# Steps of a segment sum taken from both ends, edge values multiplied into the one-hots of every fourth group

## Chip, cores and metric

The kernel runs on one core of one Trainium2 chip. The metric is the device time of one execution in microseconds (us), the median of several runs. An engine is named as the profile names it: PE is TensorE's matmul and PEld its weight load, DVE is VectorE, ACT ScalarE, POOL GpSimd, SP SyncE.

## The reference

A graph of 3125 nodes (256 features each) and 100000 weighted edges, sorted by destination, goes through one attention layer and one expert layer. What bears on the change is the attention:

```python
q, k, v = linear(x, wq, bq), linear(x, wk, bk), linear(x, wv, bv)
scores = jnp.sum(q[dst] * k[src], axis=-1) * scale
scores = scores + (edge_weight[:, None] @ we + be)[:, 0]
exp_s = jnp.exp(scores - segment_max(scores, dst)[dst])
attn = exp_s / segment_sum(exp_s, dst)[dst]
out = segment_sum(v[src] * attn[:, None], dst)
```

Then come two layer norms with a feed-forward part between them, and 32 experts, one for each node.

## The kernel before

The kernel does not gather by edge. It builds a dense table `adj` in DRAM, destination by source, whose entry is the sum of exp(edge term) over the edges of that pair; the attention that follows multiplies exp(q k) by rows of this table. The stages are: node projections with the edges prepared beside them (to about 137 us), the loop that builds `adj` (to about 745 us), attention over 25 tiles of 125 nodes (to about 1360 us), feed-forward, and experts.

**The loop.** Edges come in 392 spans of 256. Destinations come in 625 windows of 5 nodes; five nodes by 25 source tiles are 125 rows. A step is one pair of span and window that can meet, in order, so that step s has either the next span or the next window after step s-1. There are 1024 steps (`SLOTS`), two to a group, 512 groups; 16 groups are one turn, the first and the last turn are written out and 30 run in a hardware loop (`turns`, L424). One step is two chunks of 128 edges, so a group has four chunks (`GC`). For each chunk, a one-hot matrix X (128 edges x 125 rows, 1 where the row is the edge's) is multiplied by a matrix Y (128 edges x 128 columns, the edge's value in the column of its source). Per group:

- PE, `distances` (L1478): one matmul 128x512 in bf16 gives (column - source)^2 - 1 for four chunks, three groups ahead.
- ACT, `columns` (L827 to 835): four relus of 128x128 turn it into Y. The scale of each is a column of `nval_tab`, minus the edge's value, so that relu gives the value where the distance is 0, and 0 elsewhere.
- DVE and POOL, `one_hot` (L1125) and `pool_one_hots` (L654): X for four chunks, three groups ahead. DVE makes two chunks with one TENSOR_TENSOR of 128x250 (L1130), POOL the other two with a TENSOR_SCALAR each (L667), except in groups 3 and 7 of every eight (`OWN`), where DVE makes all four with two TENSOR_TENSORs.
- PE, `product` (L1484): four fp32 matmuls of 128x128, two chunks summed into one step's 125x128 result. It waits for `y_ready`, `x_ready` and, where POOL has a part, `pool_x_ready`.
- DVE, `sums` (L1140): each step's result is added to the one before it, times 1 if the window is the same and 0 if it is new (`keep_tab`, a column per step), into a ring `stage` of eight groups. All 1024 steps are one chain (L1157): step 1 of a group waits for step 0 on the semaphore `sum_ord`, and step 0 waits for step 1 of the group before on `sums_ready`:

```python
prev = stage[0:TILE, r, k - 1, :] if k else stage[0:TILE, (r - 1) % RING, GROUP - 1, :]
ins = V_.scalar_tensor_tensor(stage[0:TILE, r, k, :], prev,
                              keep_tab[0:TILE, bass.ds(g * GROUP + k, 1)], ps, ALU.mult, ALU.add)
```

- SP, `put` (L543): every two groups, two DMAs store 250 KB of `stage` into `adj`; every eight groups, three load the next `dist_rows`.

The order of DVE's instructions in the loop is written by hand: wait for the products of group g, then for k = 0 and 1 the sum of step k and the one-hot part k of group g+3. Instructions of one engine run in order; operands that depend on the loop's counter take a register instruction of DVE's queue.

**Before and after the loop.** DVE makes the tables while PE and ACT run the node projections (`skewed`, L357): `step_col` holds the step numbers, `cnt` the span of each step, `wcnt` (L1086 to 1090) the last step of each window, which PE spreads into the row numbers (`row_numbers`, L1432, called at the tenth pair of node tiles). `keep_tab` is the difference of neighbouring counts (L1107). After its last one-hots POOL gathers, for a tile of 125 nodes, 125 rows of `adj` of 12.8 KB (`fetch`, L682). Before the first two gathers it waits only for the stores of the groups that hold tiles 0 and 1 (L677 to 680), before the third for all stores. PE and ACT begin the attention when `sums_ready` has reached 512.

Of the kernel before, what the change touches and what calls it, by code (L numbers as in the profile page):

```python
# [9 lines left out]
ALU = mybir.AluOpType  # L10
# [11 lines left out]
P = 128  # L22
# [65 lines left out]
def gnn_moe(nc, x, src, dst, edge_weight, wq, bq, wk, bk, wv, bv, ws, bs, we, be, g1, b1, g2, b2,  # L88
            w_ff1, b_ff1, w_ff2, b_ff2, router_w, router_b, W1, eb1, W2, eb2, out):
    ctx = ExitStack()  # L90
    with ctx:
        def sb(name, shape, dt=F32):
            return ctx.enter_context(nc.sbuf_tensor(name, shape, dt))
# [95 lines left out]

        code_tab, nval_tab = (tables[:, i * SLOTS * SUB:(i + 1) * SLOTS * SUB] for i in range(2))  # L190
        keep_tab = tables[:, 2 * SLOTS * SUB:2 * SLOTS * SUB + SLOTS]

# [68 lines left out]
        wneg = sb("wneg", [P, SBLK])  # L261
        wcnt = sb("wcnt", [P, NW // TILE])
        arowf = sb("arowf", [P, NT])
        arow = sb("arow", [P, NT], U32)
# [177 lines left out]
        def dist_bank(j):  # L442

            return bank[(2, 3, 6, 7)[j % STAGES]]
# [154 lines left out]
        def _(pool):  # L599
# [76 lines left out]

            last_group = (2 * TILE // WIN + NS - 2) // GROUP  # L677
            early_rows = (last_group + 1) * GROUP * WIN
# [69 lines left out]
        def _(act):  # L748
# [58 lines left out]
            for b in range(SBLK):  # L807
                act.wait_ge(tabT_done, b + 1)
                ps = bank[b % 2][:, :].rearrange("p (c u i) -> p c i u", c=2, u=SUB)

                def steps(tab):
                    return tab[:, b * SUB * P:(b + 1) * SUB * P].rearrange("p (i u) -> p i u", u=SUB)

                nc.scalar.copy(steps(code_tab), ps[:, 0, :, :])
                nc.scalar.mul(steps(nval_tab), ps[:, 1, :, :], -1.0).then_inc(tab_set, 1)

# [10 lines left out]
            def columns(g, j, i):  # L827
                q = j % STAGES
                act.wait_ge(dist_done, g + 1)
                wait_from(act, prod_done, g - STAGES + 1)  # L830
                for k in range(GC):
                    i = g * GC + k
                    ins = nc.scalar.activation(Ys[:, q, k, :], dist_bank(j)[:, k * LO:(k + 1) * LO], ACT.Relu,  # L833
                                               scale=nval_tab[:, bass.ds(i, 1)])
                ins.then_inc(y_ready, 1)
# [122 lines left out]
        def _(dve):  # L958
# [37 lines left out]
            dve.wait_ge(consts_set, NCONST)  # L996

            i1 = iota_row[0:1, :]
            od(V_.tensor_tensor(cmp_o[0:1, 0:P], i1, i1, ALU.mult))
            rounded(cmp_o[0:1, P:2 * P], cmp_o[0:1, 0:P], 1.0 / P, 0.0)  # L1000
            od(V_.tensor_scalar_mul(dist_line[:, 0, :], cmp_o[0:1, P:2 * P], float(P)))
            od(V_.scalar_tensor_tensor(dist_line[:, 1, :], cmp_o[0:1, 0:P], -1.0, dist_line[:, 0, :], ALU.add, ALU.subtract))
            od(V_.tensor_copy(dist_line[:, 2, :], i1))
            V_.memset(dist_line[:, 3:DIST, :], 1.0).then_inc(dist_set, 1)

# [80 lines left out]
            for b in range(NWB):  # L1086
                od(V_.tensor_scalar(cmp_s[0:TILE, :], s_row[0:TILE, :], win_col[0:TILE, b:b + 1], None, ALU.is_le))
                od(V_.tensor_reduce(wcnt[0:TILE, b:b + 1], cmp_s[0:TILE, :], AX, ALU.add))
            od(V_.tensor_tensor(wcnt[0:TILE, :], wcnt[0:TILE, :], win_col[0:TILE, :], ALU.add))
            od(V_.tensor_scalar(wcnt[0:TILE, :], wcnt[0:TILE, :], -1.0, float(WIN), ALU.add, ALU.mult))  # L1090
            rounded(win_of[:, :], iota_row[0:TILE, 0:TILE], 1.0 / WIN, 0.5 / WIN - 0.5)
            for q in range(WIN):
                ins = V_.tensor_scalar(pick[:, q, :], win_of[:, :], float(q * (TILE // WIN)), step_col[0:TILE, 0:1], ALU.add,
                                       ALU.is_equal)
            ins.then_inc(last_set, 1)

            rounded(pmod[:, :], step_col[:, 0:1], 1.0 / WIN, 0.5 / WIN - 0.5)
            od(V_.scalar_tensor_tensor(pmod[:, :], pmod[:, :], -float(WIN), step_col[:, 0:1], ALU.mult, ALU.add))
            dve.wait_ge(spread_ps, 1)
# [4 lines left out]
            for c in range(0, SLOTS, 512):  # L1104
                n = min(512, SLOTS - c)
                od(V_.tensor_copy(c_row[:, c:c + n], bank[c // 512][:, 0:n]))
            od(V_.memset(keep_tab[:, 0:1], 0.0))  # L1107
            V_.tensor_tensor(keep_tab[:, 1:SLOTS], c_row[:, 1:SLOTS], c_row[:, 0:SLOTS - 1],
                             ALU.subtract).then_inc(keep_set, 1)
# [15 lines left out]
            def one_hot(g, s, k, j):  # L1125
                own = j % LOADG in OWN
                if k and not own:
                    return
                cols = slice(k * SUB, (k + 1) * SUB)
                ins = V_.tensor_tensor(Xs[:, s, cols, :], iota_row[:, 0:TILE].unsqueeze(1).to_broadcast([P, SUB, TILE]),  # L1130
                                       code_tab[:, bass.ds(g * GC + k * SUB, SUB)].unsqueeze(2).to_broadcast([P, SUB, TILE]),
                                       ALU.is_equal)
                if k == GROUP - 1 or not own:
                    ins.then_inc(x_ready, 1)

# [4 lines left out]
            def sums(g, j, i):  # L1140
                q, r = j % STAGES, j % RING
                dve.wait_ge(prod_done, g + 1)

                if j % 2 == 0:
                    wait_from(dve, stored[r // 2], 32 * ((BODY // RING) * i + j // RING))
                for k in range(GROUP):
                    first = isinstance(g, int) and g == 0 and k == 0
# [215 lines left out]

            od(V_.tensor_scalar(owner[0:MB, :], tincl[0:MB, :], step_col[0:MB, 0:1], None, ALU.is_le))
            od(V_.tensor_reduce(own[0:MB, :], owner[0:MB, :], AX, ALU.add))
# [291 lines left out]
```

## Time and profile before

| | us |
|---|---|
| median of 3 runs | 1660.67 (1660.09 to 1660.85) |
| the profiled execution | 1655.31 |
| its span on the core | 1653.6 |
| PE busy | 1506.8 (91%) |
| DVE busy | 1069.3 (65%) |
| ACT busy | 921.8 (56%) |
| POOL busy | 725.3 (44%) |

The span is the time from the first to the last instruction of the profiled execution. Busy times are sums over instructions of one engine with overlaps counted once. The durations below come from this one execution, which is 5.4 us faster than the median of the runs.

### The profile page before, as it was taken

The numbers are of one execution on the slowest core, as the hardware profiler recorded it, in microseconds if no ns is written. First come the engines' busy times: TensorE is split into PE (matmuls) and PEld (weight loads), VectorE is DVE, ScalarE is ACT, GpSimd is POOL, SyncE is SP. The second block draws the span as 40 slices with busy tenths as digits, with TensorE's granted clock in tenths as the row PEclk, the third lists the DMA queues.
The fourth block names the chain that finished last, engine by engine and source line by source line (L and its number), as shares of the span: only waits on it lengthen the run. The fifth ranks groups of instructions, "written<-read, shape, count | busy, mean of one in ns | idle before, by whom it ended". The sixth has DMA issues, their size and how long they took to land.

```text
span 1653.6 us, 40803 instructions
## 1 busy us (share of the span) xinstructions
PE 1506.8 (91%) x9862; PEld 1312.2 (79%) x9862; DVE 1069.3 (65%) x2995; ACT 921.8 (56%) x2928; POOL 725.3 (44%) x1149
## 2 busy tenths in 40 slices
PE   5979999999999999995999999999999979974877
PEld 5968898898898898894888888888888869962544
DVE  7735888888888888885355554555455547985222
ACT  4748999999999999992333333333333325530111
POOL 0046777777777777770011110111011006752554
PEclk9989999999999999997999999999999989986798
DMA  8163444444444444445221122211221130124663
GB/s 193 35 187 79 112 109 110 112 108 110 112 108 111 111 108 112 110 113 151 83 81 67 67 79 84 75 66 69 82 84 69 53 75 30 60 68 121 191 184 95
DMA packets 220684, 164.30 MB, mean 99 GB/s; under 512 B 45888, under 2 KB 212749, under 8 KB 217412
## 3 DMA queue, kind: packets, MB, share of 16 engines
q1 hardware_dynamic: 189690, 96.79, 23.7%
q0 software_dynamic: 16544, 57.40, 9.8%
q10 hardware_dynamic: 14400, 9.55, 2.0%
q8 instruction: 19, 0.31, 0.1%
q14 instruction: 31, 0.25, 0.1%
HBM read 82.33 MB, written 85.50 MB: 101 GB/s over the span
## 4 chain that ended last, share of the span: by engine, by line
PE 66%; DVE 14%; issue 10%; DMA 4%; DVEq 2%; ACT 2%; POOL 1%; another core or an unknown queue 0%; ACTq 0%; POOLq 0%; SPq 0%
PE bank L1527 17%; PE bank L1494 13%; PE bank L1515 13%; DVE arena L1157 7%; DVE arena L1130 4%; PE bank L1534 4%; PE bank L1478 3%; PE bank L1415 3%; PE bank L1559 3%; PE bank L1567 3%; DMA arena<-rows_dram,arena 2%; PE bank L1420 1%; PE bank L1422 1%; DMA arena<-adj,gidx 1%; PE bank L1616 1%
## 5 line engine op out<-in xcount | busy, mean ns | idle before, releaser
L833 ACT ACTIVATE arena<-bank,tables 128x128 f32<-128x128 f32 x2048 | 562.7, 377 | 43.6 <-PE bank L1478 42.9
L1494 PEld LDWEIGHTS bank<-arena 128*125 128x125 f32 x4096 | 536.4, 188 | 62.1 <-ACT arena L833 40.0
L1494 PE MATMUL bank<-arena 128*125 128x128 f32 x4096 | 559.5, 275 | 21.8 <-DVE arena L1130 10.6
L667 POOL TENSOR_SCALAR arena<-iota_row,held 128x125 f32<-128x125 f32 x768 | 465.6, 622 | 132.2 <-PE bank L1494 129.2
L1157 DVE SCALAR_TENSOR_TENSOR arena<-arena,tables,bank 125x128 f32<-125x128 f32 x1023 | 350.4, 343 | 94.0 <-DVE arena L1157 90.3
L859 ACT COPY arena<-bank 125x500 f32<-125x500 f32 (+1 forms) x175 | 90.8, 533 | 382.0 <-PE bank L1534 382.0
L1527 PE MATMUL bank<-V,arena 125*125 125x256 f32 x1250 | 297.5, 383 | 5.6 <-ACT arena L859 5.6
L1130 DVE TENSOR_TENSOR arena<-iota_row,tables 128x250 f32<-128x250 f32 x640 | 267.7, 418 | 9.0 <-issue 8.8
L1527 PEld LDWEIGHTS bank<-V,arena 125*125 125x125 f32 x1250 | 224.1, 189 | 38.2 <-ACT arena L859 10.3
L687 POOL COPY gidx<-arow 125x1 uint32 (+1 forms) x25 | 37.4, 1497 | 462.8 <-DVE wk_sb L1198 462.8
L1198 DVE CUSTOM_DVE_ANT_0 arena<-arena 125x3200 f32<-125x3200 f32 x25 | 87.3, 3493 | 222.6 <-ACT arena L842 222.6
L1478 PE MATMUL bank<-dist_rhs,arena 128*128 128x512 bf16 x512 | 193.7, 379 | 0.9 <-issue 0.9
L1515 PE MATMUL bank<-k_hi,q_hi 128*125 128x512 f32 (+1 forms) x350 | 139.2, 398 | 19.4 <-DVE wk_sb L1188 15.1
L1515 PE MATMUL bank<-k_hi,q_lo 128*125 128x512 f32 (+1 forms) x350 | 134.2, 383 | 0.0
L1515 PE MATMUL bank<-k_lo,q_hi 128*125 128x512 f32 (+1 forms) x350 | 133.9, 382 | 0.0
L842 ACT ACTIVATE arena<-arena,wk_sb 125x512 f32<-125x512 f32 (+1 forms) x175 | 115.8, 679 | 20.0 <-DVE wk_sb L1193 20.0
L1188 DVE CUSTOM_DVE_ANT_0 arena<-bank,arena 125x512 f32<-125x512 f32 (+1 forms) x175 | 103.0, 632 | 30.9 <-PE bank L1515 21.3
L942 ACT ACTIVATE arena<-bank,V 64x64 f32<-64x64 f32 x80 | 20.4, 303 | 142.0 <-PE bank L1616 60.5
L1515 PEld LDWEIGHTS bank<-k_hi,q_hi 128*125 128x125 f32 x350 | 66.5, 190 | 40.6 <-DVE wk_sb L1188 22.3
L1534 PE MATMUL bank<-ident,arena 125*125 125x125 f32 x625 | 94.9, 277 | 2.7 <-issue 2.7
L1534 PEld LDWEIGHTS bank<-ident,arena 125*125 125x125 f32 x625 | 89.2, 191 | 9.5 <-issue 3.1
L1515 PEld LDWEIGHTS bank<-k_lo,q_hi 128*125 128x125 f32 x350 | 66.6, 190 | 14.3
(240 smaller groups left out, 1589.3 us busy)
## 6 DMA issues: line engine op xcount, KB each, us to landing
adj<-arena SPq DMA_DIRECT2D x256, 224.0 KB
adj<-arena SPq DMA_DIRECT2D x256, 26.0 KB
q_dram<-arena ACTq DMA_DIRECT2D x25, 125.0 KB
wq_sb<-q_dram SPq DMA_DIRECT2D x25, 125.0 KB, 7.6
rows_dram<-tables SPq DMA_DIRECT2D x25, 125.0 KB
rows_dram<-x SPq DMA_DIRECT2D x25, 125.0 KB
arena<-term_rows SPq DMA_DIRECT2D x192, 8.0 KB
V<-in_x SPq DMA_DIRECT2D x5, 560.0 KB
```

The lines of the kernel that those rows point to most:

```text
L667: ins = nc.gpsimd.tensor_scalar(Xs[:, j % STAGES, k, :], iota_row[:, 0:TILE], held[:, h, c:c + 1], None, ALU.is_equal)
L833: ins = nc.scalar.activation(Ys[:, q, k, :], dist_bank(j)[:, k * LO:(k + 1) * LO], ACT.Relu, scale=nval_tab[:, bass.ds(i, 1)])
L842: ins = nc.scalar.activation(Z[0:TILE, s, c:c + n], Z[0:TILE, s, c:c + n], ACT.Exp, bias=nmax[:, s:s + 1])
L859: nc.scalar.copy(PT[0:TILE, s, j:j + n, :], bank[4 + g % 2][0:TILE, 0:n * TILE].rearrange("p (n d) -> p n d", n=n)).then_inc(pt_ready, 1)
L1130: ins = V_.tensor_tensor(Xs[:, s, cols, :], iota_row[:, 0:TILE].unsqueeze(1).to_broadcast([P, SUB, TILE]), code_tab[:, bass.ds(g * GC + k ...
L1157: ins = V_.scalar_tensor_tensor(stage[0:TILE, r, k, :], prev, keep_tab[0:TILE, bass.ds(g * GROUP + k, 1)], ps, ALU.mult, ALU.add)
L1188: V_.tensor_tensor_reduce(out=Z[0:TILE, s, c:c + n], in0=bank[b % 4][0:TILE, 0:n], in1=Z[0:TILE, s, c:c + n], scale=1.0, scalar=-BIG, op0= ...
L1478: mm(dist_bank(j)[:, 0:GC * LO], dist_rows[:, j // LOADG, c:c + CHUNK], dist_rhs[:, :], start=True, stop=True).then_inc(dist_done, 1)
L1494: ins = mm(o, Xs[:, j % STAGES, k, :], Ys[:, j % STAGES, k, :], start=(k % SUB == 0), stop=(k % SUB == SUB - 1))
L1515: ins = mm(bank[b % 4][0:TILE, 0:n], q[:, s, k, :], v[:, k, j, :].rearrange("p j l -> p (j l)"), start=(i == 0), stop=(i == len(parts) - 1))
L1527: ins = mm(bank[6 + s][0:TILE, 0:D], PT[0:TILE, s, j, :], V[:, j, :], start=(j == 0), stop=(j == NT - 1))
L1534: ins = tr(bank[4 + g % 2][0:TILE, j * TILE:(j + 1) * TILE], Z[0:TILE, s, (j0 + j) * LO:(j0 + j) * LO + TILE], ident[0:TILE, 0:TILE])
```

## The change

The steps are numbered from both ends: slot 2i is step i, slot 2i+1 is step 1023-i. A group thus holds one step from each end, and the two steps belong to two chains: step k of a group is added to step k of the group before. At the last group the two chains meet, with one more sum (`keep_tab` has one more column). The row numbers of a window take the last step from the lower end or the first from the upper end (`wfirst`, as many instructions again as `wcnt`). The first two gathers wait for the stores of 441 groups and not 221. In the `OWN` groups DVE makes X with four TENSOR_SCALARs of 128x125 that compare and multiply by the edge's value, each with two columns as scalars, and ACT makes Y with one relu of 128x512 without a scale. For that the distance line has its sign turned, and the table holds the value and not its negative.

```diff
-            last_group = (2 * TILE // WIN + NS - 2) // GROUP
+            last_group = 2 * TILE // WIN + NS - 2
...
-                nc.scalar.mul(steps(nval_tab), ps[:, 1, :, :], -1.0).then_inc(tab_set, 1)
+                nc.scalar.copy(steps(val_tab), ps[:, 1, :, :]).then_inc(tab_set, 1)
...
+                if j % LOADG in OWN:
+                    nc.scalar.activation(Ys[:, q, :, :], dist_bank(j)[:, 0:GC * LO].rearrange("p (k l) -> p k l", k=GC),
+                                         ACT.Relu).then_inc(y_ready, 1)
+                    return
...
+            half, odd, sign, top = (wneg[:, q:q + 1] for q in range(4))
+            rounded(half, win_col[:, 0:1], 0.5, -0.25)
+            od(V_.scalar_tensor_tensor(odd, half, -2.0, win_col[:, 0:1], ALU.mult, ALU.add))
+            od(V_.tensor_scalar(sign, odd, -2.0, 1.0, ALU.mult, ALU.add))
+            od(V_.tensor_scalar_mul(top, odd, float(SLOTS - 1)))
+            od(V_.tensor_scalar(step_col[:, :], step_col[:, :], odd, 0.5, ALU.subtract, ALU.mult))
+            od(V_.tensor_scalar(step_col[:, :], step_col[:, :], sign, top, ALU.mult, ALU.add))
...
+                od(V_.tensor_scalar(cmp_s[0:TILE, :], s_row[0:TILE, :], win_col[0:TILE, b:b + 1], None, ALU.is_lt))
+                od(V_.tensor_reduce(wfirst[0:TILE, b:b + 1], cmp_s[0:TILE, :], AX, ALU.add))
...
+            od(V_.tensor_tensor(wfirst[0:TILE, :], wfirst[0:TILE, :], win_col[0:TILE, :], ALU.add))
+            od(V_.tensor_scalar(wfirst[0:TILE, :], wfirst[0:TILE, :], -1.0, float(SLOTS // 2), ALU.add, ALU.max))
+            od(V_.tensor_scalar(wfirst[0:TILE, :], wfirst[0:TILE, :], -2.0 * WIN, float((2 * SLOTS - 1) * WIN), ALU.mult, ALU.add))
+            od(V_.tensor_tensor(wcnt[0:TILE, :], wcnt[0:TILE, :], wfirst[0:TILE, :], ALU.min))
...
-            od(V_.memset(keep_tab[:, 0:1], 0.0))
-            V_.tensor_tensor(keep_tab[:, 1:SLOTS], c_row[:, 1:SLOTS], c_row[:, 0:SLOTS - 1],
+            od(V_.memset(keep_tab[:, 0:GROUP], 0.0))
+            od(V_.tensor_tensor(keep_tab[:, 2:SLOTS:2], c_row[:, 2:SLOTS:2], c_row[:, 0:SLOTS - 2:2], ALU.subtract))
+            od(V_.tensor_tensor(keep_tab[:, 3:SLOTS:2], c_row[:, 1:SLOTS - 2:2], c_row[:, 3:SLOTS:2], ALU.subtract))
+            V_.tensor_tensor(keep_tab[:, SLOTS:SLOTS + 1], c_row[:, SLOTS - 1:SLOTS], c_row[:, SLOTS - 2:SLOTS - 1],
                              ALU.subtract).then_inc(keep_set, 1)
...
             def one_hot(g, s, k, j):
-                own = j % LOADG in OWN
-                if k and not own:
+                if j % LOADG in OWN:
+                    for c in range(k * SUB, (k + 1) * SUB):
+                        i = g * GC + c
+                        ins = V_.tensor_scalar(Xs[:, s, c, :], iota_row[:, 0:TILE], code_tab[:, bass.ds(i, 1)],
+                                               val_tab[:, bass.ds(i, 1)], ALU.is_equal, ALU.mult)
+                    if k == GROUP - 1:
+                        ins.then_inc(x_ready, 1)
+                    return
+                if k:
                     return
...
-                    if k:
-                        dve.wait_ge(sum_ord, g * (GROUP - 1) + k)
-                    elif not first:
-                        dve.wait_ge(sums_ready, g)
-                    prev = stage[0:TILE, r, k - 1, :] if k else stage[0:TILE, (r - 1) % RING, GROUP - 1, :]
+                    if not first:
+                        dve.wait_ge(sums_ready if k else sum_ord, g)
+                    prev = stage[0:TILE, (r - 1) % RING, k, :]
...
-                    ins.then_inc(sum_ord if k < GROUP - 1 else sums_ready, 1)
+                    ins.then_inc(sum_ord if k == 0 or last else sums_ready, 1)
...
+                if last:
+                    dve.wait_ge(sum_ord, NG + 1)
+                    V_.scalar_tensor_tensor(stage[0:TILE, r, 1, :], stage[0:TILE, r, 0, :], keep_tab[0:TILE, SLOTS:SLOTS + 1],
+                                            stage[0:TILE, r, 1, :], ALU.mult, ALU.add).then_inc(sums_ready, 1)
```

## Rows read from the trace of the kernel before

**Rows 1.** Windows of the loop: busy us (instructions) of each engine, granted clock, DMA share, GB/s.

```profile
200.00:700.00 500.00, 482.12 (x3781) 448.55 (x3780) 420.75 (x1365) 462.48 (x1681) 389.91 (x684) 1.00 0.45 110
```

**Rows 2.** Groups by form in 200 to 700 us: the distance matmul.

```profile
L1478 PE MATMUL bank<-dist_rhs,arena 128*128 128x512 bf16 x420 | 159.2, 379 | 0.0
```

**Rows 3.** Timelines and (last row) the chain: first and last products, first gather.

```profile
137.87 0.70 PE L1494 MATMUL bank<-arena 128*125 128x128 f32 x4 [0.86 <-ACT arena L833]
743.88 1.11 PE L1494 MATMUL bank<-arena 128*125 128x128 f32 x8 [0.59 <-DVE arena L1130]
...
742.35 21.22 DMA arena<-adj,gidx
```

**Rows 4.** Timeline of VectorE in the loop: start, length, engine, line.

```profile
401.02 0.41 DVE L1130 TENSOR_TENSOR arena<-iota_row,tables 128x250 f32<-128x250 f32 x1
401.35 0.34 DVE L1157 SCALAR_TENSOR_TENSOR arena<-arena,tables,bank 125x128 f32<-125x128 f32 x1
401.61 0.41 DVE L1130 TENSOR_TENSOR arena<-iota_row,tables 128x250 f32<-128x250 f32 x1
401.94 0.34 DVE L1157 SCALAR_TENSOR_TENSOR arena<-arena,tables,bank 125x128 f32<-125x128 f32 x1
402.53 0.35 DVE L1157 SCALAR_TENSOR_TENSOR arena<-arena,tables,bank 125x128 f32<-125x128 f32 x1 [0.25 <-DVE arena L1157]
```

**Rows 5.** Chain of work, inside the loop: start, length, what.

```profile
417.68 0.22 PE bank L1478
417.90 0.87 PE bank L1494 x8
```

**Rows 6.** Timeline of ScalarE in the loop.

```profile
407.51 4.41 ACT L833 ACTIVATE arena<-bank,tables 128x128 f32<-128x128 f32 x16 [0.48 <-PE bank L1478]
```

**Rows 7.** Lines, ns min/median/max: loop (first two), later stages; last, a timeline row.

```profile
L1130 DVE TENSOR_TENSOR arena<-iota_row,tables x525: 407/412/476, 200.4 to 699.4; 128x250 f32<-128x250 f32 x175
L667 POOL TENSOR_SCALAR arena<-iota_row,held x631: 593/606/761, 199.5 to 699.6; 128x125 f32<-128x125 f32 x158
...
L1268 DVE SCALAR_TENSOR_TENSOR x<-x,wk_sb,g_row x25: 474/942/953, 1375.7 to 1473.4; 125x256 f32<-125x256 f32 x15, 125x256 f32 x10
L687 POOL COPY gidx<-arow x25: 187/1607/1618, 741.1 to 1291.5; 125x1 uint32 x22, 125x1 uint32<-125x1 uint32 x3
...
851.42 1.82 DVE L1180 TENSOR_SCALAR arena<-arena 125x3200 f32<-125x3200 f32 x1
```

**Rows 8.** Waits in 200 to 700 us: us in total, times, longest.

```profile
DVE arena L1157 <- DVE arena L1157: 79.4, 315, 0.4
PEld bank L1494 <- ACT arena L833: 34.9, 105, 0.5
```

**Rows 9.** Timeline (first two) and lines of VectorE's tensor_scalar in the setup.

```profile
82.69 1.66 DVE L1083 TENSOR_SCALAR arena<-ident,cnt 128x128 f32<-128x128 f32 x8
84.26 0.42 DVE L1087 TENSOR_SCALAR arena<-arena,win_col 125x392 f32<-125x392 f32 x1
...
L1054 DVE TENSOR_SCALAR arena<-arena,guards x2: 755/756/756, 55.7 to 58.5; 98x1024 f32<-98x1024 f32 x2
L1026 DVE TENSOR_SCALAR arena<-arena,we_row,be_row x1: 811/811/811, 29.7 to 29.7; 98x1024 f32<-98x1024 f32 x1
```

**Rows 10.** Costliest groups of the page: ScalarE on 512 columns.

```profile
L842 ACT ACTIVATE arena<-arena,wk_sb 125x512 f32<-125x512 f32 (+1 forms) x175 | 115.8, 679 | 20.0 <-DVE wk_sb L1193 20.0
```

**Rows 11.** Timelines and (fourth row) the chain, before the loop.

```profile
7.08 1.73 DVE L1010 BATCH_NORM_STATS2 tables<-V 125x6 f32<-125x256 f32 x5 [1.51 <-DMA V<-in_x]
90.73 1.09 DVE L1093 TENSOR_SCALAR arena<-arena,step_col 125x125 f32<-125x125 f32 x5
96.32 1.15 PE L1436 MATMUL bank<-wcnt,arena 125*125 125x5 f32 x10
101.61 9.74 issue
109.53 0.95 POOL L634 DMA_INDIRECT arena<-edge_tab,cidx  x1 [0.30 <-issue]
```

More of the change, by code:

```diff
@@ L188, in gnn_moe @@
         c_row = view(SLOTS)
-        code_tab, nval_tab = (tables[:, i * SLOTS * SUB:(i + 1) * SLOTS * SUB] for i in range(2))
-        keep_tab = tables[:, 2 * SLOTS * SUB:2 * SLOTS * SUB + SLOTS]
+        code_tab, val_tab = (tables[:, i * SLOTS * SUB:(i + 1) * SLOTS * SUB] for i in range(2))
+        keep_tab = tables[:, 2 * SLOTS * SUB:2 * SLOTS * SUB + SLOTS + 1]
         h = view(2 * D, TILE).rearrange("p (s d) -> p s d", s=2)
@@ L262, in gnn_moe @@
         wcnt = sb("wcnt", [P, NW // TILE])
+        wfirst = sb("wfirst", [P, NW // TILE])
         arowf = sb("arowf", [P, NT])
@@ L674, in _ @@
             pool.wait_ge(q_stored[1], 16 * (NT // 2))
-            last_group = (2 * TILE // WIN + NS - 2) // GROUP
+            last_group = 2 * TILE // WIN + NS - 2
+            assert last_group < NG
             early_rows = (last_group + 1) * GROUP * WIN
@@ L833, in columns @@
                     ins = nc.scalar.activation(Ys[:, q, k, :], dist_bank(j)[:, k * LO:(k + 1) * LO], ACT.Relu,
-                                               scale=nval_tab[:, bass.ds(i, 1)])
+                                               scale=val_tab[:, bass.ds(i, 1)])
                 ins.then_inc(y_ready, 1)
@@ L1000, in _ @@
             rounded(cmp_o[0:1, P:2 * P], cmp_o[0:1, 0:P], 1.0 / P, 0.0)
[L1001 to L1004, printed above, removed]
+            od(V_.tensor_scalar_mul(dist_line[:, 0, :], cmp_o[0:1, P:2 * P], -float(P)))
+            od(V_.scalar_tensor_tensor(dist_line[:, 1, :], cmp_o[0:1, 0:P], -1.0, dist_line[:, 0, :], ALU.mult, ALU.subtract))
+            od(V_.tensor_scalar_add(dist_line[:, 1, :], dist_line[:, 1, :], 1.0))
+            od(V_.tensor_scalar_mul(dist_line[:, 2, :], i1, -1.0))
+            V_.memset(dist_line[:, 3:DIST, :], -1.0).then_inc(dist_set, 1)
             for part in ((0,), range(1, XLOADS)):
@@ L1088, in _ @@
                 od(V_.tensor_reduce(wcnt[0:TILE, b:b + 1], cmp_s[0:TILE, :], AX, ALU.add))
+                od(V_.tensor_scalar(cmp_s[0:TILE, :], s_row[0:TILE, :], win_col[0:TILE, b:b + 1], None, ALU.is_lt))
+                od(V_.tensor_reduce(wfirst[0:TILE, b:b + 1], cmp_s[0:TILE, :], AX, ALU.add))
             od(V_.tensor_tensor(wcnt[0:TILE, :], wcnt[0:TILE, :], win_col[0:TILE, :], ALU.add))
-            od(V_.tensor_scalar(wcnt[0:TILE, :], wcnt[0:TILE, :], -1.0, float(WIN), ALU.add, ALU.mult))
+            od(V_.tensor_scalar(wcnt[0:TILE, :], wcnt[0:TILE, :], -1.0, 2.0 * WIN, ALU.add, ALU.mult))
+            od(V_.tensor_tensor(wfirst[0:TILE, :], wfirst[0:TILE, :], win_col[0:TILE, :], ALU.add))
+            od(V_.tensor_scalar(wfirst[0:TILE, :], wfirst[0:TILE, :], -1.0, float(SLOTS // 2), ALU.add, ALU.max))
+            od(V_.tensor_scalar(wfirst[0:TILE, :], wfirst[0:TILE, :], -2.0 * WIN, float((2 * SLOTS - 1) * WIN), ALU.mult, ALU.add))
+            od(V_.tensor_tensor(wcnt[0:TILE, :], wcnt[0:TILE, :], wfirst[0:TILE, :], ALU.min))
             rounded(win_of[:, :], iota_row[0:TILE, 0:TILE], 1.0 / WIN, 0.5 / WIN - 0.5)
             for q in range(WIN):
-                ins = V_.tensor_scalar(pick[:, q, :], win_of[:, :], float(q * (TILE // WIN)), step_col[0:TILE, 0:1], ALU.add,
+                ins = V_.tensor_scalar(pick[:, q, :], win_of[:, :], float(q * (TILE // WIN)), win_col[0:TILE, 0:1], ALU.add,
                                        ALU.is_equal)
             ins.then_inc(last_set, 1)
-            rounded(pmod[:, :], step_col[:, 0:1], 1.0 / WIN, 0.5 / WIN - 0.5)
-            od(V_.scalar_tensor_tensor(pmod[:, :], pmod[:, :], -float(WIN), step_col[:, 0:1], ALU.mult, ALU.add))
+            rounded(pmod[:, :], win_col[:, 0:1], 1.0 / WIN, 0.5 / WIN - 0.5)
+            od(V_.scalar_tensor_tensor(pmod[:, :], pmod[:, :], -float(WIN), win_col[:, 0:1], ALU.mult, ALU.add))
             dve.wait_ge(spread_ps, 1)
@@ L1132, in one_hot @@
                                        ALU.is_equal)
-                if k == GROUP - 1 or not own:
-                    ins.then_inc(x_ready, 1)
+                ins.then_inc(x_ready, 1)
             for g in range(STAGES - 1):
@@ L1146, in sums @@
                 for k in range(GROUP):
-                    first = isinstance(g, int) and g == 0 and k == 0
-                    if k:
-                        dve.wait_ge(sum_ord, g * (GROUP - 1) + k)
-                    elif not first:
-                        dve.wait_ge(sums_ready, g)
-                    prev = stage[0:TILE, r, k - 1, :] if k else stage[0:TILE, (r - 1) % RING, GROUP - 1, :]
+                    first = isinstance(g, int) and g == 0
+                    last = isinstance(g, int) and g == NG - 1
+                    if not first:
+                        dve.wait_ge(sums_ready if k else sum_ord, g)
+                    prev = stage[0:TILE, (r - 1) % RING, k, :]
                     ps = product_bank(j)[0:TILE, k * LO:(k + 1) * LO]
@@ L1362, in _ @@
                                  pos[:, c].unsqueeze(2).to_broadcast(shape), ALU.is_equal).then_inc(placed, 1)
-            od(V_.tensor_scalar(owner[0:MB, :], tincl[0:MB, :], step_col[0:MB, 0:1], None, ALU.is_le))
+            od(V_.tensor_scalar(owner[0:MB, :], tincl[0:MB, :], win_col[0:MB, 0:1], None, ALU.is_le))
             od(V_.tensor_reduce(own[0:MB, :], owner[0:MB, :], AX, ALU.add))
```

## The prediction

> **What bounds it now.** I read the windows first. In 200 to 700 us, PE is busy 482 of 500 us, ACT 462, DVE 421 and POOL 390, at a granted clock of 1.00 [rows 1]. Four engines are nearly full at once, so busy shares do not name the bound; the waits and the order of the instructions must. The 420 distance matmuls, one per group, in these 500 us [rows 2] give 1.190 us a group, or 4.76 us for four groups, the period of the code (three groups shared with POOL, one that DVE makes alone). From the first products to the last it is (743.88 + 1.11 - 137.87) / 512 = 1.186 a group, 4.743 for four [rows 3].
>
> Now the time that each engine needs for four groups. **DVE**, by starts in the timeline [rows 4]: a one-hot keeps the engine 0.33 us before the next sum starts (401.02 to 401.35), a sum 0.26 before the next one-hot (401.35 to 401.61). But where a sum follows a sum, 0.59 pass (401.94 to 402.53): the second waits for the first's result, and the row names that wait. A group shared with POOL is sum, one-hot, sum, wait: 0.26 + 0.33 + 0.59 = 1.18. The group made alone is sum, one-hot, sum, one-hot: 0.26 + 0.33 + 0.26 + 0.33 = 1.18. Four groups: 4.72, the measured period within 1%. **PE**: in stretches where nothing holds it, the chain shows 0.22 for the distances and 0.87 for the products [rows 5], 1.09 a group, 4.36 for four. **ACT**: 16 relus in 4.41 us after an idle of 0.48 for which PE is named [rows 6], so about 4.4 of work. **POOL**: 6 x 0.606 = 3.64 and a small copy [rows 7].
>
> So DVE sets the pace by the latency of its own chain: 79 us of its idle time in this window is a sum that waits for a sum [rows 8]. PE and ACT stand 8% below. PEld also waits 35 us for ACT [rows 8]: ACT starts late once in four groups because the distances come late from a PE that DVE has held up.
>
> **The change, part by part.** *Two chains* [rows 4]: the sum that now follows a sum depends on the group before, finished 0.8 us earlier. The 0.59 becomes 0.26, the spacing of a sum and an independent instruction. A shared group takes 0.26 + 0.33 + 0.26 = 0.85, three of them 2.55.
>
> *One-hots of the group made alone*: two TENSOR_TENSORs at 0.33 go, four TENSOR_SCALARs of 128x125 with two pointer scalars come, which the loop does not show. The nearest row is the compare-free TENSOR_SCALAR of 128x128 with one pointer: eight start in 84.26 - 82.69 = 1.57 us, 0.196 each. Between one pointer and two lie 0.811 - 0.755 = 0.056 [rows 9]. I take 0.252, being the same kind and size. Below: 0.196, if the second pointer is free. Above: the 0.33 of a TENSOR_TENSOR with twice the elements [rows 4] plus 0.056 = 0.386. The group takes 2 x 0.26 + 4 x 0.252 = 1.53, and DVE's four groups 2.55 + 1.53 = **4.08** (3.85 to 4.61). These instructions fetch two counter-dependent columns each; today's with one show no idle time for it, and the upper bound has room for more.
>
> *The relu of 128x512*: four relus at 0.276 (4.41 / 16) [rows 6] become one, at most 0.68, the row with 512 columns [rows 10]. Three groups of 1.10 and 0.68 make 3.99 at most; below nothing is excluded but a gain would be hidden, since PE then ends last.
>
> *PE* does the same work: **4.36**. It becomes the bound, with DVE 0.28 below it, which covers one blocked wait of 0.25 [rows 4] in four groups. The one-hot of group g+3 starts when the products of g are there and PE wants it two groups, 2.18 us, later; DVE's longest group is 1.53 and such a wait. POOL, 3.64 of 4.36, still fits.
>
> *The loop*: 512 x 1.09 = 558.1 against 607.1 [rows 3, 5], a gain of 49.0. I give 2 back for waits that remain; bounds 0 and 10 (0.08 for each four groups). SP's stores are as many and as large as before, so nothing queued there changes.
>
> *Before the loop*: the eight instructions at DVE's head, on 8 columns or fewer, lie before a wait of 1.51 us for the nodes [rows 11] and then before the next parts of them. The `wfirst` block is less than the 6.47 us from the first window count (84.26) to the 125x125 compares (90.73) [rows 9, 11]. These end at 91.82 today; at 98.3 they would come after PE's row numbers, begun at 96.32: PE would stand up to 2.0. But PE stands anyway for 9.74 from 101.61, until after POOL's last gather is issued (109.53 + 0.95), and the gathers do not move [rows 11]. I take 0, bounds 0 and 2. The split subtract of `keep_tab` costs under 1 us and lies beside node projections on PE and ACT.
>
> *After the loop*: one more sum with its wait, 0.59 + 0.26 = 0.85 [rows 4]. Behind it in the queues stand the last store, the third gather and ACT's key parts; all lie under the first gather, which takes 21.22 us from 742.35, before the last products end [rows 3]. Cost 0; 0.85 without that cover. The wait of POOL for 441 stored groups instead of 221 stands ahead of the first gather, and DVE's exclusion waits for that; but it is met some 64 groups, 70 us, before POOL gets there: 0, bounds 0 and 0. The gather itself may move by 3 either way, since its rows lie twice as far apart.
>
> *Sum*: -49 + 2 + 0 + 0 = -47. On the profiled execution, 1655.31 becomes 1608.3. The runs shown have a median 5.4 above it; the same 47 off 1660.67 gives **1614**.
>
> **The rivals.** *A, the forecast*: PE bound, 1608 to 1626 (best: the floor of 49 and 3 from the gather; worst: 10 not gained, 2 lost before the loop and 3 at the gather).
>
> *B, DVE stays the bound*: the new instructions come near the upper price, or POOL and DVE hold each other up a little. At 0.36 each, four groups take 2.55 + 0.52 + 1.44 = 4.51: 128 x (4.743 - 4.51) = 30, **1631**; at 0.386, 17, 1644. For it: DVE's margin is only 0.28. Against: the like row is far cheaper.
>
> *C, slower, POOL holds DVE up*: a TENSOR_SCALAR of DVE waits while an instruction of POOL runs. POOL is busy 78% [rows 1] with pieces of 0.606 [rows 7]. If each waits out a whole piece, it takes 0.78 x (0.606 + 0.196) + 0.22 x 0.252 = 0.68; DVE's four groups take 2.55 + 0.52 + 2.72 = 5.79, and the time is 1660.7 + 128 x (5.79 - 4.743) = **1795**. With half a piece, 0.78 x (0.303 + 0.252) + 0.06 = 0.49, so 5.03, **1697**. It decides from (4.743 - 2.55 - 0.52) / 4 = 0.42 on. For it: a three-operand sum of 125x256 in the feed-forward, where POOL adds too, takes 0.474 at least and 0.942 in the median; a POOL copy of 125 numbers takes 0.187 at least and 1.607 in the median, where it falls beside DVE's TENSOR_SCALAR of 1.82 us [rows 7]. So the two do block each other. Against: in the loop DVE's one-hots, beside the same POOL instructions, take 407 to 476 ns, 412 in the median, and POOL's 593 to 761 [rows 7]; nobody waits out a piece of 606.
> The Trainium skill, "SBUF — State Buffer", section "Who interferes with whom", has a rule that speaks for C: a VectorE instruction that uses both ports and a GpSimd instruction contend for a shared pair, whoever issues first holds it for the whole instruction, and the other "fully blocks". It counts TENSOR_SCALAR among those that can use both ports, and two SBUF inputs as contending with GpSimd's reads. By that rule the answer would be C's upper figure, 1795; by the loop's rows it is A's. The rule as worded would have held the present one-hots too, and the rows limit that to some 70 ns.
>
> *D, no change*: the shortened waits were only PE's pace seen from DVE, and PE keeps 1.186 for a reason that the rows don't name: 1661. For it: waits circle here, DVE waits for PE and PE for DVE. Against: PE runs at 1.09 as soon as nobody is late [rows 5], and DVE's sum of starts gives the period by itself.
>
> **How the numbers follow.** A 0.70, B 0.15, C 0.10, D 0.05. The predicted time is A's. The range 1608 to 1645 takes A and B and leaves out C and D, 0.15. A measurement of this kernel can tell 0.2%, 3.3 us, from no change. Faster: A and B, 0.85. Same: D, 0.05. Slower: C, 0.10. A's own range is 1608 to 1626.
>
> **What would show it.** Right: in the window of the loop PE nearly 500 of 500; distances at 1.09 a group; the wait of a sum for a sum all but gone; DVE's idle time put down to PE's products; ACT with about 0.4 idle in four groups; the four new instructions 0.20 to 0.30 apart. B: PE waits for DVE's new line once in four groups. C: the new instructions last 0.6 or more, or POOL's grow well beyond 606 ns and PE waits for POOL. Wrong before the loop: the first product starts later than 137.87. Wrong after it: the first gather longer than 21, or issued after the last products. If the loop takes 560 us and the total is not near 1614, the error lies outside the loop.

## The result and the profile after

| | before | after |
|---|---|---|
| median of 8 runs each, us | 1658.69 (1655.97 to 1660.85) | 1629.09 (1626.14 to 1633.67) |
| ratio, 95% interval | | 0.9823 [0.9808, 0.9838] |
| profiled execution, us | 1655.31 | 1632.69 |
| first product to start of first gather, us | 604.5 | 572.7 |

The change gains 29.6 us, 17 fewer than the forecast's 47; 1614 was counted from a median of 1660.67. In the profiled executions the loop, from the first product to the start of the first gather, gives 31.7, and the stages around it lose 9 of that again (2.3 before the loop, 2.7 in the first gather, the rest in later stages that the change doesn't touch). Between the medians 29.6 remain, so most of those 9 seem to belong to this pair of executions and not to the change.

Windows of the loop in the changed kernel, columns as in [rows 1], but 450 us long (200 to 650), since the loop ends earlier:

```profile
200.00:650.00 450.00, 447.92 (x3606) 424.01 (x3605) 425.94 (x1502) 383.72 (x1301) 406.57 (x651) 1.00 0.47 117
```

Groups by form in the same window: the distance matmul, one for each group, and the products, which leave eight records a group, two for each of four matmuls:

```profile
L1510 PE MATMUL bank<-dist_rhs,arena 128*128 128x512 bf16 x401 | 152.0, 379 | 0.0
L1526 PE MATMUL bank<-arena 128*125 128x128 f32 x3205 | 427.4, 274 | 2.1
```

401 groups in 450 us make 1.122 a group against 1.190 [rows 2], 4.49 for four. PE is now busy 447.9 of 450, as the forecast wanted, but its floor is 1.09. **A PE that is busy 99.5% still runs 3% below its rate**: a product's record lasts 274 ns in the mean, while eight start within 0.87 [rows 5], 109 ns apart, so a short stand lies under spans that overlap. So the reader should count groups, not tenths. The waits of that window (us, times, longest):

```profile
ACT arena L839 <- PE bank L1510: 65.9, 150, 0.6
POOL arena L668 <- PE bank L1526: 44.3, 51, 0.9
DVE arena L1185 <- PE bank L1526: 24.2, 101, 0.3
PEld bank L1526 <- ACT arena L839: 10.2, 50, 0.2
```

The 79 us of a sum that waits for a sum [rows 8] are gone. What PE waits for is the last row: 50 waits in 401 groups, one in eight. The timeline around one of them (start, length, engine, line; in brackets the idle time before the row and its releaser):

```profile
399.93 0.60 DVE L1185 SCALAR_TENSOR_TENSOR arena<-arena,tables,bank 125x128 f32<-125x128 f32 x2
...
401.40 1.04 PE L1526 MATMUL bank<-arena 128*125 128x128 f32 x8
401.64 0.61 ACT L834 ACTIVATE arena<-bank 128x512 f32<-128x512 f32 x1
402.27 0.38 PE L1510 MATMUL bank<-dist_rhs,arena 128*128 128x512 bf16 x1
402.33 0.35 DVE L1185 SCALAR_TENSOR_TENSOR arena<-arena,tables,bank 125x128 f32<-125x128 f32 x1 [0.33 <-PE bank L1526]
402.59 0.65 DVE L1152 TENSOR_SCALAR arena<-iota_row,tables 128x125 f32<-128x125 f32 x2
402.80 2.23 ACT L839 ACTIVATE arena<-bank,tables 128x128 f32<-128x128 f32 x8 [0.55 <-PE bank L1510]
403.16 0.33 DVE L1185 SCALAR_TENSOR_TENSOR arena<-arena,tables,bank 125x128 f32<-125x128 f32 x1
403.42 0.65 DVE L1152 TENSOR_SCALAR arena<-iota_row,tables 128x125 f32<-128x125 f32 x2
404.18 0.51 PEld L1526 LDWEIGHTS bank<-arena 128*125 128x125 f32 x4 [0.20 <-ACT arena L839]
...
406.79 0.35 DVE L1185 SCALAR_TENSOR_TENSOR arena<-arena,tables,bank 125x128 f32<-125x128 f32 x1 [0.15 <-PE bank L1526]
407.05 0.59 DVE L1152 TENSOR_SCALAR arena<-iota_row,tables 128x125 f32<-128x125 f32 x2
407.82 0.59 DVE L1152 TENSOR_SCALAR arena<-iota_row,tables 128x125 f32<-128x125 f32 x2
```

and the chain of the same place (start, length, what). Between two products PE issues the distance matmul in the middle of a group, so a group ends after half of an x8 row:

```profile
401.56 0.87 PE bank L1526 x8
403.52 0.21 PE bank L1510
403.74 0.44 PE bank L1526 x4
404.18 0.04 issue
404.21 0.67 PE bank L1526 x4
```

Read the two together. The products of group g end at 402.00 (401.56 and half of 0.87). VectorE starts its sum at 402.33, after 0.33 of idle, and makes sum, two TENSOR_SCALARs, sum, two TENSOR_SCALARs; the last ends at 404.07 (403.42 + 0.65). PEld loads the new X at 404.18, where it has stood for 0.20: it could have begun at 403.98, when its last load ended. The chain loses 0.04 as "issue" (time in which the profile shows no wait) and 0.23 in the next row (0.67 for four matmuls that elsewhere take 0.44): 0.27. In the other group that DVE makes alone, at 406.79, the idle time is 0.15, each pair takes 0.59 and PE does not stand. Once in eight groups 0.27, 64 times, is 17 us; and (1.122 - 1.09) x 512 = 16.4. That is nearly the whole of what the loop lacks.

PEld's row names ScalarE's L839, four relus of the group after the one it waits for. The relu of the late group itself, L834, was done at 402.25 (401.64 + 0.61). The last X operand ended 0.11 before PEld started: DVE is the one that was late; a releaser is inferred, and the relu that PEld needed had long been done.

One line of VectorE and of GpSimd in that window (ns min/median/max):

```profile
L1152 DVE TENSOR_SCALAR arena<-iota_row,tables x401: 329/342/460, 200.3 to 649.8; 128x125 f32<-128x125 f32 x134
...
L668 POOL TENSOR_SCALAR arena<-iota_row,held x601: 594/617/868, 200.0 to 649.6; 128x125 f32<-128x125 f32 x151
```

The new TENSOR_SCALARs take 329 to 460 ns, and from one's start to the next instruction's (its slot) it is 0.255 (407.05 to 407.56 for two) to 0.285 (402.59 to 403.16), as means of two. GpSimd's one-hots grow from 606 to 617 in the median, and from 761 to 868 at most [rows 7].

Timelines and (last row) the chain outside the loop, the rows that answer to [rows 3, 11]:

```profile
97.99 1.25 PE L1468 MATMUL bank<-wcnt,arena 125*125 125x5 f32 x10 [2.14 <-issue]
...
140.21 0.70 PE L1526 MATMUL bank<-arena 128*125 128x128 f32 x4 [0.86 <-ACT arena L839]
...
712.95 23.93 DMA arena<-adj,gidx
```

The row numbers start 1.67 later than 96.32, the first product 2.34 later than 137.87, and the first gather takes 23.93 for 21.22.

### The profile page after: what moved, and what is told of

Its sections match the earlier page's. It is cut to its first block, busy times and chain, and to the rows that moved or that the text cites. A ratio compares the mean times of both kernels' runs of the same rounds, so it can differ in the third digit from the quotient of the medians.

```text
span 1631.0 us, 40581 instructions
## 1 busy us (share of the span) xinstructions
PE 1494.6 (92%) x9862; PEld 1307.5 (80%) x9862; DVE 1108.3 (68%) x3277; ACT 849.8 (52%) x2544; POOL 770.4 (47%) x1149
## 4 chain that ended last, share of the span: by engine, by line
PE 85%; DMA 4%; DVE 3%; issue 2%; ACT 2%; another core or an unknown queue 1%; POOL 1%; ACTq 0%; SPq 0%; POOLq 0%; DVEq 0%
PE bank L1526 28%; PE bank L1559 17%; PE bank L1547 13%; PE bank L1510 7%; PE bank L1566 4%; PE bank L1591 3%; PE bank L1447 3%; PE bank L1599 3%; DMA arena<-rows_dram,arena 2%; DMA arena<-adj,gidx 1%; PE bank L1648 1%; PE bank L1660 1%; PE bank L1452 1%; PE bank L1454 1%
## 5 line engine op out<-in xcount | busy, mean ns | idle before, releaser
L1526 PE MATMUL bank<-arena 128*125 128x128 f32 x4096 | 545.0, 274 | 3.7 <-ACT arena L839 0.9
L668 POOL TENSOR_SCALAR arena<-iota_row,held 128x125 f32<-128x125 f32 x768 | 494.3, 661 | 55.9 <-PE bank L1526 53.8
L839 ACT ACTIVATE arena<-bank,tables 128x128 f32<-128x128 f32 x1536 | 428.3, 370 | 82.8 <-PE bank L1510 82.8
L1185 DVE SCALAR_TENSOR_TENSOR arena<-arena,tables,bank 125x128 f32<-125x128 f32 x1022 | 330.6, 340 | 29.9 <-PE bank L1526 29.1
L1160 DVE TENSOR_TENSOR arena<-iota_row,tables 128x250 f32<-128x250 f32 x384 | 157.7, 411 | 8.5 <-issue 8.4
L1547 PE MATMUL bank<-k_hi,q_hi 128*125 128x512 f32 (+1 forms) x350 | 138.9, 397 | 23.5 <-DVE wk_sb L1220 19.3
L1152 DVE TENSOR_SCALAR arena<-iota_row,tables 128x125 f32<-128x125 f32 x512 | 158.8, 359 | 0.0
```

Of the source, the lines that this page charges most:

```text
L668: ins = nc.gpsimd.tensor_scalar(Xs[:, j % STAGES, k, :], iota_row[:, 0:TILE], held[:, h, c:c + 1], None, ALU.is_equal)
L1152: ins = V_.tensor_scalar(Xs[:, s, c, :], iota_row[:, 0:TILE], code_tab[:, bass.ds(i, 1)], val_tab[:, bass.ds(i, 1)], ALU.is_equal, ALU.mult)
L1526: ins = mm(o, Xs[:, j % STAGES, k, :], Ys[:, j % STAGES, k, :], start=(k % SUB == 0), stop=(k % SUB == SUB - 1))
L1547: ins = mm(bank[b % 4][0:TILE, 0:n], q[:, s, k, :], v[:, k, j, :].rearrange("p j l -> p (j l)"), start=(i == 0), stop=(i == len(parts) - 1))
```

## Experiments

The theory: the loop is PE's, but once in eight groups DVE's four new one-hots come 0.2 late, because they stand behind the wait for the products in DVE's hand-written order. Rivals: GpSimd and VectorE hold each other up; the big relu is late, as the row names ScalarE; the setup or the gather takes the missing time. The first four ran on one chip, beside 9 runs of the kernel before (1661.48), the last three on another, beside 7 (1660.98).

**The one-hots ahead of the wait.** In the groups in question DVE makes X of g+3 before it waits for the products of g. The buffer of that X is free, since the products of g-1 have been waited for.

```diff
+                ahead = (j + STAGES - 1) % LOADG in OWN and not (isinstance(i, int) and i == TURNS - 1 and j > BODY - STAGES)
+                if ahead:
+                    for k in range(GROUP):
+                        one_hot(g + STAGES - 1, (q - 1) % STAGES, k, j + STAGES - 1)
                 dve.wait_ge(prod_done, g + 1)
...
-                    if not (isinstance(i, int) and i == TURNS - 1 and j > BODY - STAGES):
+                    if not ahead and not (isinstance(i, int) and i == TURNS - 1 and j > BODY - STAGES):
```

> The four multiplying one-hots of group g+3 stand ahead of DVE's wait for the products of group g, and nothing else changes. Theory (late X): PE still loses 0.25 us once in eight groups because X of group 3 of eight is made only after the products of three groups earlier are seen, and is ready 2.35 us later where PE wants it after 2.18. Then eight groups fall from 8.97 to 8.72 to 8.78 us and the total by 12 to 17 us against the changed kernel. Rival (POOL late) and rival (ACT late, as the waits name it): eight groups stay above 8.90, total within 4 us.

Measured: 1614.22 us (1613.28 to 1617.76), ratio to before 0.9723 [0.9705, 0.9741], against 0.9823 for the change. Its windows, 200 to 650 us, and two of its groups by form:

```profile
200.00:650.00 450.00, 445.91 (x3643) 433.71 (x3720) 444.45 (x1550) 393.17 (x1345) 437.66 (x673) 1.00 0.49 120
```

```profile
L1514 PEld LDWEIGHTS bank<-dist_rhs,arena 128*128 128x128 bf16 x413 | 40.4, 98 | 0.0
L668 POOL TENSOR_SCALAR arena<-iota_row,held 128x125 f32<-128x125 f32 x621 | 426.4, 702 | 12.3 <-PE bank L1530 10.4
```

413 groups, counted by the weight loads of the distances, are 1.0896 each in 450 us, PE's floor. (This trace holds records of only 335 of the 413 distance matmuls, so PE's busy time in the first row can't be compared with the 447.92 of the changed kernel.) PEld no longer stands in the waits. The same instructions, in another order, give 15 us. GpSimd's one-hots now take 702 ns in the mean, for 659 in the changed kernel, and the loop is no slower for it. The mechanism is shown: at the place where they stood, behind the wait, the four one-hots came late; ahead of it, at no smaller cost, they don't.

**The two chains alone.** The groups that DVE makes alone are as in the kernel before: two TENSOR_TENSORs, four scaled relus, the old sign.

```diff
...
-                if j % LOADG in OWN:
-                    nc.scalar.activation(Ys[:, q, :, :], dist_bank(j)[:, 0:GC * LO].rearrange("p (k l) -> p k l", k=GC),
-                                         ACT.Relu).then_inc(y_ready, 1)
-                    return
...
-                    for c in range(k * SUB, (k + 1) * SUB):
-                        i = g * GC + c
-                        ins = V_.tensor_scalar(Xs[:, s, c, :], iota_row[:, 0:TILE], code_tab[:, bass.ds(i, 1)],
-                                               val_tab[:, bass.ds(i, 1)], ALU.is_equal, ALU.mult)
...
+                own = j % LOADG in OWN
+                if k and not own:
                     return
...
```

> Two chains of sums as changed, but the edge values, the four relus with a scale and DVE's two wide one-hots as in the kernel before. Late X: DVE needs 2.55 + 1.18 = 3.73 for four groups, PE 4.36, ACT 4 x 4 x 0.271 = 4.34, so 4.38 to 4.50 for four groups: as fast as the full change or up to 12 us faster. Rival (the single relu is needed): ACT close behind PE holds it at 4.6 or more, 15 us or more slower than the full change.

Measured: 1614.97 us (1614.64 to 1615.97), ratio 0.9723 [0.9704, 0.9742]. Its windows and the weight load of the distances, one for each group:

```profile
200.00:650.00 450.00, 445.91 (x3643) 433.71 (x3720) 406.24 (x1344) 449.49 (x1654) 398.48 (x673) 1.00 0.49 120
```

```profile
L1499 PEld LDWEIGHTS bank<-dist_rhs,arena 128*128 128x128 bf16 x413 | 40.4, 98 | 0.0
```

413 groups again, 4.36 for four, a little under the 4.38 to 4.50 expected. The chains alone bring the whole gain, and **the second half of the change costs 14 us** beside them (1629.1 against 1615.0). The single relu had nothing to give: without it ScalarE is busy 449.5 of 450 us, and PE is at its floor all the same. The one-hots stand behind the wait here too, but a pair takes 0.33 and not 0.51 to 0.57, and X is in time: place and cost together made it late.

**The edge values and the single relu alone**, on the old single chain (the diff is against the kernel before; the sign of the distance line and the table go with it):

```diff
...
+                if j % LOADG in OWN:
+                    nc.scalar.activation(Ys[:, q, :, :], dist_bank(j)[:, 0:GC * LO].rearrange("p (k l) -> p k l", k=GC),
+                                         ACT.Relu).then_inc(y_ready, 1)
+                    return
...
+                if j % LOADG in OWN:
+                    for c in range(k * SUB, (k + 1) * SUB):
+                        i = g * GC + c
+                        ins = V_.tensor_scalar(Xs[:, s, c, :], iota_row[:, 0:TILE], code_tab[:, bass.ds(i, 1)],
+                                               val_tab[:, bass.ds(i, 1)], ALU.is_equal, ALU.mult)
```

> Edge values multiplied into DVE's one-hots and one relu of 128x512 as changed, but the steps in one chain as before. If the chain's latency was the bound: three groups of 1.18 and one of 2 x 0.26 + 4 x 0.26 = 1.56 make 5.10 for four, 128 x (5.10 - 4.74) = 45 us slower than before, near 1703. Rival (ACT was the bound, its relief is the gain): faster than before, near 1635.

Measured: 1726.83 us (1725.62 to 1728.08), ratio 1.0394 [1.0374, 1.0415]; 341 groups in 450 us, 5.28 for four. That is 65 us slower than before and not 45: the direction was as expected, the price of the one-hots too low. The timeline of a group that DVE makes alone:

```profile
404.20 0.35 DVE L1168 SCALAR_TENSOR_TENSOR arena<-arena,tables,bank 125x128 f32<-125x128 f32 x1 [0.23 <-DVE arena L1168]
404.47 0.71 DVE L1134 TENSOR_SCALAR arena<-iota_row,tables 128x125 f32<-128x125 f32 x2
405.10 0.33 DVE L1168 SCALAR_TENSOR_TENSOR arena<-arena,tables,bank 125x128 f32<-125x128 f32 x1
405.36 0.65 DVE L1134 TENSOR_SCALAR arena<-iota_row,tables 128x125 f32<-128x125 f32 x2
405.93 0.33 DVE L1168 SCALAR_TENSOR_TENSOR arena<-arena,tables,bank 125x128 f32<-125x128 f32 x1
```

Here DVE sets the pace, so its time can be read off: 0.27, 0.63 for two TENSOR_SCALARs, 0.26, 0.57 for two, 1.73 in all for the group; with three of 1.18 that is 5.27. On the old chain each pair stood in place of one TENSOR_TENSOR of 0.33. The slot is 0.285 to 0.315, above the 0.252 forecast.

**GpSimd lighter.** In two of the shared groups of every eight GpSimd leaves out one of its two one-hots (so its X keeps old numbers there).

```diff
                 for k in range(SUB, GC):
+                    if not isinstance(i, int) and j % LOADG in (1, 5) and k == SUB:
+                        continue
```

> The changed kernel, but from the second turn on POOL leaves out one of its two one-hots in groups 1 and 5 of eight, so those chunks keep older one-hots and the sums are of other edges; POOL has 10 instructions in eight groups, not 12. Late X: eight groups stay at 8.90 to 8.97 (a little less if POOL's reads no longer lengthen DVE's one-hots). Rival (POOL late): 8.72 to 8.80, total 11 us or more below the changed kernel.

Measured: 1631.62 us (1629.13 to 1633.93), ratio 0.9816 [0.9795, 0.9837], 401 groups in 450 us. Its waits, GpSimd's and PEld's rows:

```profile
POOL arena L670 <- PE bank L1528: 109.0, 151, 0.9
PEld bank L1528 <- ACT arena L841: 10.0, 50, 0.2
```

GpSimd idles 109 us for 44, and PEld stands 50 times for 10.0 us as before. GpSimd being late is not the cause. Its one-hots still ran beside the late ones of VectorE, so the run doesn't tell what these lose by it.

**Four relus, without a scale, for the single one:**

```diff
-                    nc.scalar.activation(Ys[:, q, :, :], dist_bank(j)[:, 0:GC * LO].rearrange("p (k l) -> p k l", k=GC),
-                                         ACT.Relu).then_inc(y_ready, 1)
+                    for k in range(GC):
+                        ins = nc.scalar.activation(Ys[:, q, k, :], dist_bank(j)[:, k * LO:(k + 1) * LO], ACT.Relu)
+                    ins.then_inc(y_ready, 1)
```

> The changed kernel with four relus of 128x128 without a scale in every fourth group in place of the one of 128x512; DVE's multiplying one-hots stay. Late X: the single relu bought nothing, ACT at about 4 x 4 x 0.271 = 4.34 for four groups still fits under the 4.49 that the late one-hots leave, so the loop stays at 8.95 to 9.05 for eight groups, total within 5 us of the changed kernel. Rival (ACT late, as the waits name it): ACT gets 0.5 us later in every fourth group and eight groups rise to 9.3 or more, total 20 us slower or more.

Measured: 1629.53 us (1628.15 to 1630.07), ratio 0.9804 [0.9784, 0.9824]. Groups by form, the relus in question and the weight load of the distances:

```profile
L835 ACT ACTIVATE arena<-bank 128x128 f32<-128x128 f32 x401 | 80.0, 309 | 0.0
L1511 PEld LDWEIGHTS bank<-dist_rhs,arena 128*128 128x128 bf16 x400 | 39.1, 98 | 0.0
```

400 groups, and the same time. The form of the relu does not matter, for or against.

**No `wfirst`.** The window counts from the upper end are left out, so the row numbers are other ones and the gathers read other rows.

```diff
-                od(V_.tensor_scalar(cmp_s[0:TILE, :], s_row[0:TILE, :], win_col[0:TILE, b:b + 1], None, ALU.is_lt))
-                od(V_.tensor_reduce(wfirst[0:TILE, b:b + 1], cmp_s[0:TILE, :], AX, ALU.add))
...
```

> The changed kernel without the block that finds the first step of each window, so tiles of the upper windows gather other rows of adj than they should (the same number of bytes). If that block moves the loop's start, the row numbers start near 96.3 and the first product near 137.9 again, 2 us earlier than in the changed kernel. Rival (the stand while the edge table is gathered varies by itself from build to build): the first product lies anywhere between 138 and 141. Total within 5 us of the changed kernel by either.

Measured: 1628.89 us (1628.3 to 1629.57), ratio 0.9803 [0.9783, 0.9822]. Two rows of its timeline, the row numbers and the first product:

```profile
95.91 1.16 PE L1462 MATMUL bank<-wcnt,arena 125*125 125x5 f32 x10
140.54 0.70 PE L1520 MATMUL bank<-arena 128*125 128x128 f32 x4 [0.86 <-ACT arena L839]
```

The row numbers come 2.08 earlier than in the changed kernel, and the first product no earlier: PE's stand takes up the delay, and what moves the first product is another thing.

**The changed kernel once more**, beside the last two:

> The changed kernel once more, on the chip of the two runs beside it: 1629 within 4 us, eight groups at 8.97, first product at 140.2 if the build fixes it, else between 138 and 141.

Measured: 1630.19 us (1627.79 to 1635.44), ratio 0.9816 [0.9787, 0.9844]; first product at 140.30, near the 140.21 of the same kernel above; first gather 23.48. The medians of the last two experiments lie inside the range of these runs.

## Why the prediction was right in direction and 15 us off

**The bound before: right.** DVE's chain set the pace. With the chain split and nothing else changed, PE ran at the 1.09 that [rows 5] give, and 46.5 us went (1661.48 to 1614.97): the forecast's 47. In part that is luck: from the first product to the first gather it took 555.4 there (140.13 to 695.51), 49.1 less than before, so the 2 given back for waits in the loop were not needed, and 2.6 were lost outside it, where the forecast had 0. Rival D is out. The time that came, 1629.1, lies 3 us above A's own range, inside the range of A and B, for the reason below.

**DVE's work for four groups: mis-sized, without effect by itself.** The forecast was 4.08. DVE waits 24 us for PE's products in some 50 times eight groups, 0.48 in 8.98, so its work is 8.50 in eight, 4.25 in four: inside the bounds of 3.85 to 4.61, and under PE's 4.36. A sum after a sum takes 0.26 as forecast (two in 0.60 from 399.93, of which the last lasts 0.34); the TENSOR_SCALAR takes 0.255 to 0.285, not 0.252. Rival B needed 0.36 for each: its time, 1631, is close to what came, but its mechanism isn't what happened, since the same instructions in another place reach 1614. B's sign, PE waiting for DVE's new line, did come, once in eight groups and not in four.

**The step that failed:** "The one-hot of group g+3 starts when the products of g are there and PE wants it two groups, 2.18 us, later; DVE's longest group is 1.53 and such a wait". 1.78 would have left 0.40. The runs showed 2.07 against 1.98. On DVE's side, 0.33 from the end of the products to the sum in place of 0.25, and 1.74 for the group in place of 1.53 (402.33 to 404.07: the slots are longer, and the last instruction counts by its length, not by its slot). Then 0.11 passes until PEld starts. On PE's side, X is loaded as weights, and PEld was ready for it at 403.98, 0.20 before the matmul's turn. The step used throughput figures for a latency, at both ends. The 2 us given back for waits that remain, with a bound of 10, should have been 16.

A sign of it stood in the kernel before, and was misread: the 35 us that PEld waits once in four groups were put down to a late ACT [rows 8]. Two rows of that kernel's timeline:

```profile
410.62 0.41 DVE L1130 TENSOR_TENSOR arena<-iota_row,tables 128x250 f32<-128x250 f32 x1
...
411.15 0.51 PEld L1494 LDWEIGHTS bank<-arena 128*125 128x125 f32 x4 [0.28 <-ACT arena L833]
```

The second one-hot of the group made alone ended at 411.03, 0.12 before PEld started, the same distance as in the changed kernel. There too X came last, by this reading.

**The relu: right that a gain is hidden.** It takes 0.61, under the bound of 0.68. The forecast counted the second half of the change as free; it was the half that costs.

**Rival C: a little of it, no decision.** The forecast's point of decision was 0.42 for an instruction; the slots stay at 0.255 to 0.285 in the changed kernel and 0.285 to 0.315 on the old chain, as means of two. (C's upper price adds the wait to 0.196, its lower one to 0.252; with 0.252 in both the upper would be some 1818, which changes no chance.) The Trainium skill, "SBUF — State Buffer", section "Who interferes with whom", has the loser of the shared port pair blocked for the winner's whole instruction. In the changed kernel's loop VectorE's one-hot reaches 460 ns from 329, and GpSimd's 868 from 594, so the most that either was seen to lose is 0.13 and 0.27: some holding up shows, but no wait of a whole 606 ns; the measurement decides here. Taking away a sixth of GpSimd's one-hots left PE's wait as it was, with the others still beside VectorE's late ones.

**Before the loop: the reason held, the bounds did not.** `wfirst` delays the row numbers by about 2, PE's stand takes it up, and without it the time is the same within the range of the runs. But the forecast named a first product later than 137.87 as its sign of being wrong, with 2 at most, and it came 2.34 later. The first product, 137.87 before, was at 138.9 to 141.1 in all the changed kernels, without `wfirst` too; what moves it by 1 to 3 stays open.

**After the loop: right within its bounds.** The extra sum (715.38) lies under the first gather, which starts at 712.95. That gather took 22.3 to 24.4 in the seven runs and 23.9 in the changed kernel, for 21.22; it took 24.36 with the single chain, where the rows stand as they did before, so the spacing of the rows isn't the reason. The sign that the forecast named, a gather longer than 21, came; its bound of 3 held the 2.7 of the changed kernel.

**Why only one of the two groups in eight is late.** From the end of the products to the end of the last one-hot it is 2.07 in the late group and 1.79 in the other (406.62, where the chain has the next half x8 row end, to 407.82 + 0.59). The trace tells the 0.28 apart. A row of VectorE's register instructions (ns min/median/max; first and last start), and a timeline in the late group:

```profile
L439 DVEq FUSED_REGOPS  x50: 53/53/53, 204.2 to 644.8; - x50
...
402.78 0.62 POOL L668 TENSOR_SCALAR arena<-iota_row,held 128x125 f32<-128x125 f32 x1
402.85 0.39 DVE L1152 TENSOR_SCALAR arena<-iota_row,tables 128x125 f32<-128x125 f32 x1
403.38 0.60 POOL L668 TENSOR_SCALAR arena<-iota_row,held 128x125 f32<-128x125 f32 x1
403.42 0.40 DVE L1152 TENSOR_SCALAR arena<-iota_row,tables 128x125 f32<-128x125 f32 x1
```

0.17 is the idle time, 0.33 against 0.15: in one group of eight VectorE works out the count of stores that frees a part of the ring `stage`, and this register instruction (L439, in `wait_from`) comes only after the products have been waited for. It ran 50 times in 401 groups, at 402.0 here, and each of the 50 longer idle times follows it. The other 0.11 to 0.12 are two of the four one-hots: they start 0.04 and 0.07 after a one-hot of GpSimd and take slots of 0.31 to 0.32; the other two, and all four of the other group, start at no such moment and take 0.25 to 0.26. It is so in all 50 late groups of the window and in none of the others. An estimate from these numbers: without the first part PEld would have come some 0.03 late (1.90 + 0.11 against 1.98), without the second some 0.08, in place of 0.20. No run took either part away by itself, and that GpSimd's start is what lengthens a slot is read from the times alone.

## What to carry to other kernels

When the bound moves from an engine to PE, that engine's sum of slots is no longer the test: follow one operand from the event that lets its maker start to the weight load that takes it, with the ends and the load's lead counted. Work that doesn't depend on a wait belongs ahead of it; here the order alone was worth 15 us. The best versions are the change with the one-hots ahead (1614.22) and the two chains alone (1614.97), which are level. Run each half of a change by itself: the half that gave everything hid the half that cost.

## What the hardware showed that was not expected

PE's busy share was 99.5% with a stall in it, and that share depends on which records a trace holds: the same kernel once more shows 444.13 busy of 450 us, with 326 of 401 distance matmuls recorded. A row of waits named ScalarE where VectorE was the last to finish. ScalarE at 449.5 busy of 450 us slowed nothing. In the changed kernel's loop a TENSOR_SCALAR of VectorE that starts 0.04 to 0.07 after a one-hot of GpSimd keeps its engine about 0.06 longer than the others do. GpSimd's one-hot went from 621 ns in the mean to 702 where VectorE's TENSOR_SCALARs were moved, with no loss of time.
